# A language-model block on one core: VectorE takes 14 instead of 8 of the 32 final residual adds

## The chip, the cores and the metric

The kernel runs on one core of a Trainium2 chip. A core has five engines that run their own instruction streams and meet through semaphores: PE (TensorE, matrix products), DVE (VectorE), ACT (ScalarE), POOL (GpSimd) and SP (SyncE, which here only issues DMAs). 16 DMA engines move data between the device's memory (HBM) and the core's on-chip memory (SBUF). PE writes into PSUM, 8 banks of 128 partitions x 512 f32. The metric is the device time of one launch in microseconds (us), the median of several runs.

## The reference

Four sequences of 512 tokens, 1024 features. A low-rank embedding, one attention layer with 8 heads, and a feed-forward layer whose weights are int4 numbers with one scale for every 128 inputs:

```python
h = _L0_tok_ref(x, A, B)
h = h + attn(_layernorm(h), Wqk_w, Wqk_b, Wv_w, Wv_b, Wo_w, Wo_b)
h = h + ffn(_layernorm(h), gate_q, gate_s, up_q, up_s, down_q, down_s)
# ffn, I = 3584 rows in the middle, groups of G = 128:
Wg, Wu, Wd = dequant(gate_q, gate_s), dequant(up_q, up_s), dequant(down_q, down_s)
intermediate = silu(x @ Wg.T) * (x @ Wu.T)
return intermediate @ Wd.T
```

The last `h +` is what the change touches: the output of the feed-forward layer is added to the residual `h`, 2048 tokens x 1024 features in f32.

## The kernel before

After embedding, attention and layer norm (until about 281 us) the feed-forward layer runs to the end. It is cut into 56 cells (`CELLS`): 28 tiles of 128 middle rows, each for the two halves of the tokens. In a cell PE makes gate and up products (lines 1284 and 1285, PSUM banks 0 to 3), ScalarE scales and evaluates them, VectorE multiplies (lines 1007, 1012), GpSimd splits the result into two f16 parts (lines 526, 528), and PE multiplies it with the down weights (line 1271, banks 4 to 7, 16 products of 128 features x 512 tokens per cell). VectorE adds each of these, scaled, to the accumulator `acc` (line 996, `down_add`). `acc` lies feature-major, and it covers the SBUF of `hres`, so the residual rows were saved to HBM (`hkeep`) before.

`schedule` calls `slot(s, r, i)` on each engine: four slots written out, a loop of 12 x 4 slots, and then the rest, up to slot 57, written out. Slots 56 and 57 have no gate or up products any more. They hold the last 24 down products (PE lags by one to two cells) and the drain.

The drain has 32 half tiles x, each of 128 tokens x 512 features; `tail_tile(x)` gives token tile t and half j. x = 0 to 15 are token tiles 0 to 7, x = 16 to 31 are 8 to 15. For each x PE transposes four blocks of `acc` into PSUM bank x % 4 (`transpose_out`, line 1252, called Tx below). It waits at x = 0, 8, 16 and 24 for the accumulations that complete the accumulators it reads, and from x = 4 on for bank x % 4 to be emptied. Slot 56 has T0 to T15 between its 16 down products, slot 57 has T16 to T23 between the last 8, then T24 to T31.

Then the residual is added in one of two ways. Either ScalarE copies the bank to one of two staging buffers (line 720) and GpSimd adds that to the reloaded residual (line 578), or, where `dve_tile(x)` says so, VectorE adds straight from PSUM (line 1032, `out_add`). Both write in place in `htile(t)`: token tiles 0 to 4 lie in `wreg`, 5 to 7 in `sums`, 8 to 15 in `xT`. SP reloads these residual tiles from `hkeep` (lines 434 and 438, the last eight once PE no longer needs that part of `xT`), and issues one DMA of 256 KB for each finished half tile, strictly in the order of x (line 445), after a wait for GpSimd (`pool_out`) or VectorE (`dve_out`).

In VectorE's program `slot` runs the accumulations of a slot by q: first q = 14 and 15 of the slot before, then q = 0 to 13. PE's ring of four banks (`DRING`) lets it be four accumulations ahead of VectorE.

Of the kernel before, what the change touches and what calls it, by code (L numbers as in the profile page):

```python
# [16 lines left out]
def lm_tower_kernel(nc, ids, A_T, B_T, wqkv_T, qkv_b, wo_T, wo_b, gu_q, gu_s, dn_q, dn_s, out):  # L17


    NT = ids.shape[1]  # L20
# [21 lines left out]
    with ctx:  # L42
# [3 lines left out]
        def sem(name):  # L46
            return ctx.enter_context(nc.semaphore(name))
# [105 lines left out]
        def htile(t):  # L153

            if t < 5:
                return flat[:, (3 + t) * D:(4 + t) * D]
            if t < TB * 2:
                return sums[:, (t - 4) * D:(t - 3) * D]
            return xwords[:, (t - 2 * TB) * D:(t - 2 * TB + 1) * D]
# [3 lines left out]
        def bank(i, n=1):  # L163
            return banks[:, i, :] if n == 1 else banks[:, i:i + n, :]
# [87 lines left out]
        hkeep_in = sem("hkeep_in")  # L252
# [53 lines left out]
        CELLS = 2 * IT  # L306
# [14 lines left out]
        def has_cell(r):  # L321
            return 0 <= r < CELLS

        def gap_down(r, q):

            c = r - 2 if q < KD else r - 1
            if not has_cell(c):
                return None
            return c, (q + KD if q < KD else q - KD)

        def tail_tile(x):
            return x // 16 * 8 + x % 8, x // 8 % 2
# [3 lines left out]
            return (r - CELLS) * 16 + q  # L336

        def dve_tile(x):
            return x >= 16 and x % 2 == 1

        def dve_tiles(x):
            return sum(dve_tile(y) for y in range(x))
# [3 lines left out]
        def stand(eng):  # L346

            eng.sem_inc(waited, 1)
# [3 lines left out]
        def _(sp):  # L352
# [86 lines left out]
            for x in range(2 * NT):  # L439
                t, j = tail_tile(x)  # L440
                if dve_tile(x):
                    sp.wait_ge(dve_out, dve_tiles(x) + 1)
                else:
                    sp.wait_ge(pool_out, x - dve_tiles(x) + 1)
                sp.dma_start(out[t * P:(t + 1) * P, j * S:(j + 1) * S], htile(t)[:, j * S:(j + 1) * S])\
                    .then_inc(out_done, 16)
# [4 lines left out]
        def _(pool):  # L451
# [122 lines left out]
            for n, x in enumerate([x for x in range(2 * NT) if not dve_tile(x)]):  # L574
                t, j = tail_tile(x)
                hv = htile(t)[:, j * S:(j + 1) * S]
                pool.wait_ge(stage_made, n + 1)
                pool.tensor_tensor(hv, hv, stages(n), ALU.add).then_inc(pool_out, 1)  # L578
# [145 lines left out]
        def _(dve):  # L724
# [43 lines left out]
            for m in range(2):  # L768
                x = dve.tensor_reduce(smax[:, m:m + 1], gs[:, :, m, :], AX.XY, ALU.max, apply_absolute_value=True)
# [215 lines left out]
            def down_add(s, r, q):  # L985

                c, x = gap_down(r, q)
                h, blk, a = x // 2, x % 2, c // 2 % 2
                ps = bank(4 + q % DRING)
                av = acc[:, h, (c % 2 * 2 + blk) * S:(c % 2 * 2 + blk + 1) * S]  # L990
                sc = cur[:, a, 2 * KD + h:2 * KD + h + 1]
                dve.wait_ge(down_ps, (s - r + c) * HALVES + x + 1)
                if c < 2:
                    dve.tensor_scalar(av, ps, sc, None, ALU.mult).then_inc(down_added, 1)
                else:
                    dve.scalar_tensor_tensor(out=av, in0=ps, scalar=sc, in1=av, op0=ALU.mult, op1=ALU.add)\  # L996
                        .then_inc(down_added, 1)

            def slot(s, r, i):
                if has_cell(r - 1):  # L1000
                    a = (r - 1) // 2 % 2
                    if r % 2 == 1:
                        dve.wait_ge(cur_set, i + 1)
                        stand(dve)
                    for h in range(2):
                        dve.wait_ge(tanh_made, s * 2 - 1 + h)
                        dve.scalar_tensor_tensor(out=tz[:, h, :], in0=tz[:, h, :], scalar=1.0, in1=bank(h),  # L1007
                                                 op0=ALU.add, op1=ALU.mult).then_inc(m_made, 1)
                    for h in range(2):
                        dve.wait_ge(m_made, s * 2 - 1 + h)  # L1010
                        dve.wait_ge(up_ps, s * HALVES - 1 + h)
                        dve.scalar_tensor_tensor(out=tz[:, h, :], in0=tz[:, h, :],  # L1012
                                                 scalar=cur[:, a, 2 * KD - 1:2 * KD], in1=bank(2 + h),
                                                 op0=ALU.mult, op1=ALU.mult).then_inc(z_made, 1)

                for q in (14, 15):
                    if gap_down(r - 1, q):
                        down_add(s - 1, r - 1, q)
                for q in range(14):
                    if gap_down(r, q):  # L1020
                        down_add(s, r, q)
                    if r == CELLS + 1 and q < KD:
                        out_add(16 + q)

            def out_add(x):
                if x == 17:
                    dve.wait_ge(hkeep_in, 16 * NT)
                if dve_tile(x):
                    t, j = tail_tile(x)
                    hv = htile(t)[:, j * S:(j + 1) * S]  # L1030
                    dve.wait_ge(outT_ps, x + 1)
                    dve.tensor_tensor(hv, bank(x % 4), hv, ALU.add).then_inc(dve_out, 1)

            schedule(dve, slot)
            for x in range(24, 32):
                out_add(x)
# [314 lines left out]
```

## Time and profile before

| what | us |
|---|---|
| median of 3 runs | 1483.31 (1483.04 to 1485.75) |
| the profiled execution | 1482.25, its span 1480.4 |
| PE busy | 1391.1 (94%), 6571 matmuls |
| ScalarE busy | 1097.8 (74%) |
| VectorE busy | 970.3 (66%) |
| GpSimd busy | 372.3 (25%) |
| DMA moved | 82.09 MB, 55 GB/s on average |

The span is the time from the first to the last event of the profile. Shares of busy time are averages over all stages; of the last 1/40 of the span the page shows GpSimd at 8 tenths, where it has 2 in the slices before. The feed-forward cells take 20.7 us each; the drain begins at about 1443 us. All times below are us from the start of the span.

### The profile page before, as it was taken

The numbers are of one execution on the slowest core, as the hardware profiler recorded it, in microseconds if no ns is written. First come the engines' busy times: TensorE is split into PE (matmuls) and PEld (weight loads), VectorE is DVE, ScalarE is ACT, GpSimd is POOL, SyncE is SP. The second block draws the span as 40 slices with busy tenths as digits, with TensorE's granted clock in tenths as the row PEclk, the third lists the DMA queues.
The fourth block names the chain that finished last, engine by engine and source line by source line (L and its number), as shares of the span: only waits on it lengthen the run. The fifth ranks groups of instructions, "written<-read, shape, count | busy, mean of one in ns | idle before, by whom it ended". The sixth has DMA issues, their size and how long they took to land.

```text
span 1480.4 us, 20788 instructions
## 1 busy us (share of the span) xinstructions
PE 1391.1 (94%) x6571; PEld 628.5 (42%) x6571; DVE 970.3 (66%) x1429; ACT 1097.8 (74%) x1193; POOL 372.3 (25%) x493
## 2 busy tenths in 40 slices
PE   5568988799999999999999999999999999999997
PEld 2213334334444444444444444444444444444445
DVE  4648747347666676666666676666766667666666
ACT  1447858787787777877787777877778777877773
POOL 5311111122122221222212222222212222122218
PEclk7569999899999999999999999999999999999998
DMA  3770003310111101111011111111011110111226
GB/s 81 165 120 1 1 29 128 128 43 17 42 43 43 43 28 43 43 43 30 27 43 43 43 31 40 43 43 40 16 43 43 43 43 28 43 43 61 96 114 228
DMA packets 36018, 82.09 MB, mean 55 GB/s; under 512 B 6114, under 2 KB 16771, under 8 KB 35984
## 3 DMA queue, kind: packets, MB, share of 16 engines
q1 hardware_dynamic: 35376, 81.49, 17.7%
q0 software_dynamic: 512, 0.13, 0.1%
q8 instruction: 19, 0.31, 0.1%
q14 instruction: 15, 0.12, 0.0%
q10 hardware_dynamic: 96, 0.04, 0.0%
HBM read 61.37 MB, written 19.92 MB: 55 GB/s over the span
## 4 chain that ended last, share of the span: by engine, by line
PE 85%; ACT 5%; POOL 3%; DVE 2%; issue 2%; DMA 2%; SPq 0%; ACTq 0%; POOLq 0%; DVEq 0%
PE banks L1284 26%; PE banks L1285 26%; PE banks L1271 25%; PE banks L1164 2%; PE banks L1145 2%; ACT sums L707 1%; PE banks L1134 1%; PE banks L1227 1%; POOL wreg L578 1%; ACT hres L697 1%; ACT xT L652 1%; DMA qkd<-hres 1%; POOL xT L578 1%; ACT hres L649 1%; PE banks L1053 1%
## 5 line engine op out<-in xcount | busy, mean ns | idle before, releaser
L996 DVE SCALAR_TENSOR_TENSOR hres<-banks,cur,hres 128x512 f32<-128x512 f32 x864 | 630.6, 748 | 320.7 <-PE banks L1271 319.8
L1284 PE MATMUL banks<-xT,wreg 128*128 128x512 f16 x1792 | 681.0, 380 | 3.5 <-DVE xT L950 1.4
L1285 PE MATMUL banks<-xT,wreg 128*128 128x512 f16 x1792 | 680.7, 380 | 0.0
L667 ACT ACTIVATE banks<-banks,cur 128x1024 f32<-128x1024 f32 x392 | 426.5, 1088 | 159.9 <-PE banks L1285 159.3
L1271 PE MATMUL banks<-zT,wreg 128*128 128x512 f16 x1792 | 533.8, 380 | 0.0
L670 ACT ACTIVATE banks<-banks,cur 128x1024 f32<-128x1024 f32 x392 | 426.6, 1088 | 80.1 <-PE banks L1285 79.7
L1284 PEld LDWEIGHTS banks<-xT,wreg 128*128 128x128 f16 x1792 | 175.3, 98 | 228.6 <-DVE sums L1012 10.0
L1271 PEld LDWEIGHTS banks<-zT,wreg 128*128 128x128 f16 x1792 | 175.6, 98 | 206.4
L1285 PEld LDWEIGHTS banks<-xT,wreg 128*128 128x128 f16 x1792 | 175.7, 98 | 205.7 <-issue 1.6
L526 POOL CAST zT<-sums 128x512 f16<-128x512 f32 x112 | 68.6, 613 | 723.0 <-DVE sums L1012 723.0
L528 POOL TENSOR_TENSOR zT<-sums,zT 128x512 f16<-128x512 f32 x112 | 129.7, 1158 | 9.0
L931 DVE TENSOR_REDUCE nmax<-banks 128x2 f32<-128x1024 f32 x64 | 77.9, 1221 | 47.3 <-PE banks L1134 43.8
L1007 DVE SCALAR_TENSOR_TENSOR sums<-sums,banks 128x512 f32<-128x512 f32 x112 | 72.0, 684 | 49.0 <-ACT sums L676 49.0
L511 POOL CAST wreg<-qst 128x1024 f16<-128x1024 int32 x84 | 85.7, 1039 | 15.2 <-PE banks L1164 10.7
L1012 DVE SCALAR_TENSOR_TENSOR sums<-sums,cur,banks 128x512 f32<-128x512 f32 x112 | 78.4, 741 | 0.0
L1145 PE MATMUL banks<-xT 98*128 98x512 bf16 x128 | 54.0, 425 | 23.3 <-ACT hres L649 18.0
L676 ACT ACTIVATE sums<-banks,cur 128x512 f32<-128x512 f32 x112 | 70.5, 684 | 0.0
L649 ACT ACTIVATE hres<-banks 128x512 f32<-128x512 f32 x64 | 35.9, 598 | 19.7 <-DMA hres<-hres 15.7
L1134 PE MATMUL banks<-xT 96*128 96x512 bf16 x128 | 44.9, 439 | 2.6 <-ACT tab L625 2.0
L515 POOL COPY cur<-tab 128x24 f32 (+1 forms) x28 | 5.8, 206 | 151.8 <-issue 151.8
L649 ACT ACTIVATE wreg<-banks 128x512 f32<-128x512 f32 x64 | 36.2, 597 | 3.8 <-PE banks L1145 2.2
L498 POOL CAST nparts<-nmax 128x4 bf16<-128x4 f32 x32 | 7.6, 236 | 120.3 <-DVE nmax L931 120.3
(147 smaller groups left out, 609.2 us busy)
## 6 DMA issues: line engine op xcount, KB each, us to landing
qst<-gu_q SPq DMA_DIRECT2D x56, 512.0 KB, 3.2
qst<-dn_q SPq DMA_DIRECT2D x28, 512.0 KB, 4.6
hkeep<-hres SPq DMA_DIRECT2D x16, 512.0 KB, 2.6
xT<-qkd SPq DMA_DIRECT2D x36, 128.0 KB, 6.0
xT<-hkeep SPq DMA_DIRECT2D x8, 512.0 KB, 6.6
out<-xT SPq DMA_DIRECT2D x16, 256.0 KB, 3.1
qkd<-hres SPq DMA_DIRECT2D x8, 384.0 KB, 3.0
wreg<-hkeep SPq DMA_DIRECT2D x5, 512.0 KB, 7.0
```

The lines of the kernel that those rows point to most:

```text
L511: pool.tensor_copy(dst, qst[:, odd, :]).then_inc(cast_made, 1)
L528: pool.tensor_tensor(zT[:, z, 1, h, :], tz[:, h, :], zT[:, z, 0, h, :], ALU.subtract)\
L649: act.activation(exps(u - 2)[:, k, :], bank(4 + k % 2), ACT.Exp).then_inc(ex_made, 1)
L667: act.activation(bank(0, 2), bank(0, 2), ACT.Copy, scale=cur[:, a, k:k + 1])\
L670: act.activation(bank(2, 2), bank(2, 2), ACT.Copy, scale=cur[:, a, KD + k:KD + k + 1])\
L931: dve.reduce_max(nmax[:, u % 2, 2 * a:2 * a + 2], bank(2 * a, 2), AX.X, negate=True)\
L996: dve.scalar_tensor_tensor(out=av, in0=ps, scalar=sc, in1=av, op0=ALU.mult, op1=ALU.add)\
L1012: dve.scalar_tensor_tensor(out=tz[:, h, :], in0=tz[:, h, :], scalar=cur[:, a, 2 * KD - 1:2 * KD], in1=bank(2 + h), op0=ALU.mult, op1=ALU.m ...
L1145: pe.matmul(bank(4 + k % 2), kT[0:KM, u - 2, k * P:(k + 1) * P], qT[0:KM, u - 2, :], start=True, stop=True).then_inc(scoreT_ps, 1)
L1271: m = pe.matmul(bank(4 + q % DRING), wdn[:, ca, h * P:(h + 1) * P], zT[:, c % 2, zp, blk, :], start=(zp == 0), stop=(zp == 1))
L1284: pe.matmul(bank(2 * m + h), w, xT[:, 2 * p + h, k, 0, :], start=(k == 0), stop=False, skip_group_check=k > 0)
L1285: pe.matmul(bank(2 * m + h), w, xT[:, 2 * p + h, k, 1, :], start=False, stop=True, skip_group_check=k > 0)\
```

## The change

`dve_tile` selects more half tiles, and `slot` of VectorE calls `out_add` at more places, each behind the accumulation that has the same place in PE's program. Before, VectorE adds x = 17, 19, 21, 23, 25, 27, 29, 31. Now it adds 3, 7, 11, 15, 17, 19, 21, 23, 25, and 27 to 31. The other engines' programs follow from `dve_tile`: ScalarE and GpSimd handle 18 half tiles instead of 24, and SP and PE wait for the engine that has the half tile. The wait for the reloaded residual moves with VectorE's first half tile.

```diff
         def dve_tile(x):
-            return x >= 16 and x % 2 == 1
+            if x < 16:
+                return x % 4 == 3
+            return x % 2 == 1 or x >= 28
...
                 for q in (14, 15):
                     if gap_down(r - 1, q):
                         down_add(s - 1, r - 1, q)
+                    if r == CELLS + 1:
+                        out_add(q)
                 for q in range(14):
                     if gap_down(r, q):
                         down_add(s, r, q)
+                    if r == CELLS:
+                        out_add(q)
                     if r == CELLS + 1 and q < KD:
                         out_add(16 + q)
...
             def out_add(x):
-                if x == 17:
-                    dve.wait_ge(hkeep_in, 16 * NT)
                 if dve_tile(x):
+                    if dve_tiles(x) == 0:
+                        dve.wait_ge(hkeep_in, 16 * NT)
```

VectorE's program from the last product of gate and up to its end, before. Line 996 is an accumulation, line 1032 a residual add.

```order
L1007 SCALAR_TENSOR_TENSOR sums<-sums,banks 128x512 [waits tanh_made] x2
L1012 SCALAR_TENSOR_TENSOR sums<-sums,cur,banks 128x512 [waits up_ps,m_made] x2
L996 SCALAR_TENSOR_TENSOR hres<-banks,cur,hres 128x512 [waits down_ps] x20
L1032 TENSOR_TENSOR xT<-banks,xT 128x512 [waits outT_ps,hkeep_in]
L996 SCALAR_TENSOR_TENSOR hres<-banks,cur,hres 128x512 [waits down_ps] x2
L1032 TENSOR_TENSOR xT<-banks,xT 128x512 [waits outT_ps]
L996 SCALAR_TENSOR_TENSOR hres<-banks,cur,hres 128x512 [waits down_ps] x2
L1032 TENSOR_TENSOR xT<-banks,xT 128x512 [waits outT_ps]
L996 SCALAR_TENSOR_TENSOR hres<-banks,cur,hres 128x512 [waits down_ps] x2
L1032 TENSOR_TENSOR xT<-banks,xT 128x512 [waits outT_ps] x5
```

The same stretch now; these lines are two (accumulation, line 998) or six (residual add, line 1038) higher.

```order
L998 SCALAR_TENSOR_TENSOR hres<-banks,cur,hres 128x512 [waits down_ps] x6
L1038 TENSOR_TENSOR wreg<-banks,wreg 128x512 [waits outT_ps,hkeep_in]
L998 SCALAR_TENSOR_TENSOR hres<-banks,cur,hres 128x512 [waits down_ps] x4
L1038 TENSOR_TENSOR sums<-banks,sums 128x512 [waits outT_ps]
L998 SCALAR_TENSOR_TENSOR hres<-banks,cur,hres 128x512 [waits down_ps] x4
L1038 TENSOR_TENSOR wreg<-banks,wreg 128x512 [waits outT_ps]
L998 SCALAR_TENSOR_TENSOR hres<-banks,cur,hres 128x512 [waits down_ps] x4
L1038 TENSOR_TENSOR sums<-banks,sums 128x512 [waits outT_ps]
L998 SCALAR_TENSOR_TENSOR hres<-banks,cur,hres 128x512 [waits down_ps] x2
L1038 TENSOR_TENSOR xT<-banks,xT 128x512 [waits outT_ps]
...
L1038 TENSOR_TENSOR xT<-banks,xT 128x512 [waits outT_ps] x7
```

The residual adds of x = 3, 7, 11 and 15 now stand between accumulations that followed each other, with the wait on the reload (`hkeep_in`) at the first of them; the pattern for x = 17 to 23 is as before, and the last row is x = 23, 25 and 27 to 31.

SP's output DMAs of the first half, before:

```order
L445 DMA out<-wreg 128x512 [waits pool_out] x5
L445 DMA out<-sums 128x512 [waits pool_out] x3
L445 DMA out<-wreg 128x512 [waits pool_out] x5
L445 DMA out<-sums 128x512 [waits pool_out] x3
L445 DMA out<-xT 128x512 [waits pool_out]
```

And now:

```order
L447 DMA out<-wreg 128x512 [waits pool_out] x3
L447 DMA out<-wreg 128x512 [waits dve_out]
L447 DMA out<-wreg 128x512 [waits pool_out]
L447 DMA out<-sums 128x512 [waits pool_out] x2
L447 DMA out<-sums 128x512 [waits dve_out]
```

The order of the DMAs is the same; every fourth waits for VectorE instead of GpSimd.

## Rows read from the trace of the kernel before

**Rows 1.** Chain of waits, 1437 us to the end: start, us, engine and line.

```profile
1444.95 0.60 ACT sums L720
...
1445.69 6.19 POOL wreg L578 x5
...
1465.42 8.61 POOL xT L578 x7
1474.04 1.22 POOLq L42
```

**Rows 2.** Instructions of line 578: duration in ns, min/median/max.

```profile
L578 POOL TENSOR_TENSOR wreg<-wreg,sums x10: 1257/1269/1279, 1445.7 to 1460.5; 128x512 f32<-128x512 f32 x10
```

**Rows 3.** SP timeline, a wait of SP, an issue group of the DMA view.

```profile
1466.68 3.29 SPq L445 DMA_DIRECT2D out<-xT  x6
...
1469.14 3.85 SPq L445 DMA_DIRECT2D out<-xT  x6
...
1473.03 3.80 SPq L445 DMA_DIRECT2D out<-xT  x6
...
SPq L42 <- DMA out<-xT: 3.2, 1, 3.2
...
out<-wreg SPq DMA_DIRECT2D x10, 256.0 KB, 2.0
```

**Rows 4.** Windows: PE, PEld, DVE, ACT, POOL, PE clock, DMA share, GB/s.

```profile
1460.00:1465.00 5.00, 4.39 (x25) 2.40 (x26) 4.12 (x6) 2.39 (x4) 5.00 (x5) 1.00 0.56 210
...
1468.00:1472.00 4.00, 3.41 (x31) 3.22 (x30) 3.05 (x6) 2.08 (x4) 4.00 (x4) 1.00 1.03 380
1472.00:1473.00 1.00, 0.49 (x5) 0.25 (x3) 0.82 (x2) 0.37 (x2) 1.00 (x2) 1.00 0.79 295
1473.00:1478.00 5.00, 0.00 (x0) 0.00 (x0) 0.22 (x1) 0.51 (x1) 2.26 (x2) 0.71 1.02 383
```

**Rows 5.** DMA queues, packets, MB, share: 1469 to 1470.8, then 1478.8 to 1480.1.

```profile
q8 instruction: 1, 0.02, 3.0%
...
q1 hardware_dynamic: 17, 0.02, 4.7%
```

**Rows 6.** ScalarE timeline: start, us, operation, [idle before, releaser].

```profile
1469.47 0.60 ACT L720 ACTIVATE sums<-banks 128x512 f32<-128x512 f32 x1 [0.90 <-PE banks L1252]
```

**Rows 7.** PE timeline: T3, T4, its next down product, T5, T13, T24 on.

```profile
1447.12 0.94 PE L1252 MATMUL banks<-identf,hres 128*128 128x128 f32 x4
...
1448.33 0.60 PE L1252 MATMUL banks<-identf,hres 128*128 128x128 f32 x4
1448.77 0.59 PE L1271 MATMUL banks<-zT,wreg 128*128 128x512 f16 x2
1449.20 0.60 PE L1252 MATMUL banks<-identf,hres 128*128 128x128 f32 x4
...
1456.34 0.65 PE L1252 MATMUL banks<-identf,hres 128*128 128x128 f32 x4
...
1468.78 3.71 PE L1252 MATMUL banks<-identf,hres 128*128 128x128 f32 x32 [0.59 <-DVE hres L996]
```

**Rows 8.** VectorE timeline, x = 21, the last accumulations, x = 23, x = 25.

```profile
1466.06 0.75 DVE L996 SCALAR_TENSOR_TENSOR hres<-banks,cur,hres 128x512 f32<-128x512 f32 x1 [0.32 <-PE banks L1271]
1466.73 0.68 DVE L1032 TENSOR_TENSOR xT<-banks,xT 128x512 f32<-128x512 f32 x1
1467.32 1.40 DVE L996 SCALAR_TENSOR_TENSOR hres<-banks,cur,hres 128x512 f32<-128x512 f32 x2
1468.64 0.68 DVE L1032 TENSOR_TENSOR xT<-banks,xT 128x512 f32<-128x512 f32 x1
1469.91 0.69 DVE L1032 TENSOR_TENSOR xT<-banks,xT 128x512 f32<-128x512 f32 x1 [0.59 <-PE banks L1252]
```

**Rows 9.** The last reloads: SP timeline; DMA view of 1415 to 1440; windows.

```profile
1419.27 3.87 SPq L438 DMA_DIRECT2D xT<-hkeep  x8
...
xT<-hkeep SPq DMA_DIRECT2D x8, 512.0 KB, 6.6
...
1432.00:1435.00 3.00, 3.00 (x16) 1.35 (x15) 1.56 (x3) 2.42 (x3) 0.00 (x0) 1.00 0.00 0
```

## The prediction

> **What bounds the kernel now.** I read the chain of waits from its end first [rows 1]. The last 30 us are one engine: after ScalarE's first copy at 1444.95, GpSimd's residual adds of line 578 follow without a gap from 1445.69, 24 of them, to 1475.3. An add lasts 1.27 us alone [rows 2]; in the row of seven one starts every 1.23 us (8.61/7). So the profile names GpSimd. The span ends only at 1480.4, 5.1 us after its last add, and a single output transfer lands in 2.0 us [rows 3]. The windows say why [rows 4]: up to 1465 the DMA engines are half busy (share 0.56, 210 GB/s: one 256 KB half tile per GpSimd add), but from 1468 to 1478 their share is about 1.0 at 380 to 383 GB/s, with one short dip (1472 to 1473). In that stretch the SP queue issues 12 half tiles back to back, 0.64 us each [rows 3], instead of waiting for adds. So the tail has two stages: GpSimd is late until about 1467, then the output queue carries 16 half tiles in one stream. 256 KB at 383 GB/s is 0.684 us. Check: half tile 16 is issued at 1466.68 [rows 3], it lands 2.0 later, 15 more take 15 x 0.684 = 10.3: 1478.9. The last lands at 1480.1 (issue done at 1476.83, plus the wait of 3.2 [rows 3]), 1.2 later. The trace shows why [rows 5]: an instruction fetch (3.0% of 16 engines over 1.8 us, 0.86 us) sat on one DMA engine inside the stream, and at the end (1478.8 on) 4.7% x 16 x 1.3 = 1.0 us of packets are left, the work of one engine. From the landing to the end of the span there are 0.3 us.
>
> **The first half of the drain.** Numbers x are the half tiles, Tx the PE transposes into PSUM. Removed: 6 of the 24 GpSimd adds and 6 ScalarE copies (0.60 us each [rows 6]); added: 6 VectorE adds. x = 3, 7, 11, 15 fall in the first half. Per four half tiles the engines then need:
> GpSimd 3 x 1.23 = 3.69; PE 4 x 0.87 = 3.48 (a down-projection pair and a Tx take 0.44 + 0.43 [rows 7]); VectorE 4 x 0.67 + 0.61 = 3.29 (0.67 from an accumulation's start to the next start where work is ready, 0.61 from a residual add's to the next [rows 8]). So GpSimd still sets the first half, but four half tiles take 3.69 instead of 4.92. One small wait comes: T4 is at 1448.33, hand-offs are 0.70 from Tx to ScalarE (1468.78 to 1469.47 [rows 6, 7]) and 0.74 from there to GpSimd (1444.95 to 1445.69 [rows 1]), so GpSimd's fourth add starts at 1449.77 instead of 1449.38. Nine adds later it starts x = 16: 1449.77 + 9 x 1.23 = 1460.84, done 1462.1. Before, x = 16 is issued at 1466.68: 4.6 us earlier. This is not the gain yet.
>
> **The second half.** PE is no longer held by the drain of its PSUM banks: T13 stays at 1456.34 [rows 7], T15 comes at 1456.34 + 2 x 0.87 = 1458.08. VectorE's add of x = 15 starts at 1458.78. From there VectorE is the slowest: 4 residual adds (15, 17, 19, 21) and the last 8 accumulations before the one of x = 23, 4 x 0.61 + 8 x 0.67 = 7.8, per two half tiles 1.95 against 1.74 on PE and 1.23 on GpSimd. The last accumulation ends at 1466.6. Every T from T24 on reads accumulators that it completes, as now: its start to T24 is 1467.99 to 1468.78 = 0.79 [rows 7, 8]. T24 comes at 1465.9 + 0.8 = 1466.7, 2.1 us earlier. ScalarE starts at 1467.4, GpSimd at 1468.15, x = 24 is ready at 1469.4. GpSimd's last add (x = 26) ends at 1468.15 + 1.23 + 1.27 = 1470.65. VectorE's last: T27 at 1466.7 + 3 x 0.43, add at 1468.7, then 4 x 0.61 + 0.69: x = 31 done at 1471.8. All engines are done 3.5 us earlier than now.
>
> **The outputs.** Half tiles 16 to 23 are ready between 1462.1 and about 1467.4, 5.3 us for 8 x 0.684 = 5.5 us of transfers, so the queue is nearly empty by 1469.4. Then x = 24 to 31 follow within 2.4 us, faster than they can be carried. The end is a stream of 8 half tiles instead of 16: 1469.45 + 2.0 + 7 x 0.684 = 1476.25, plus 0.3: the span would be 1476.6. The instruction fetch: it sits before 1470.7, while PE is near T28 (1468.78 + 4 x 0.43 = 1470.5). If it belongs to PE's program, whose instruction count doesn't change, it moves with PE by 2.1 us, to about 1468.4, on the tail of half tile 23, and the pause before x = 24 (first bytes some 0.8 us after the issue) absorbs it. I take 0.2 us for hand-offs that my rows round off: gain 3.6 us. The bounds: 4.6 if VectorE keeps up with PE's 1.74 (four pairs, 4 x 0.21 = 0.8, on the 3.8 of the sum); 1.7 if the fetch stays in the last stream (0.9) and VectorE works at its unpipelined 0.75 and 0.69 us (8 x 0.08 + 4 x 0.08 = 1.0).
> Of the transfer rate the trace shows 383 GB/s over 5 us [rows 4]. The Trainium skill, "DMA: Bandwidth & Descriptors", Specifications, gives about 358 GB/s as the limit of HBM for one core; by that a half tile is 0.73 us and the last stream 7 x 0.05 = 0.35 us longer, a gain of about 3.3. The row disagrees with it and decides here.
>
> **The moved wait.** VectorE's wait for all reloaded residual tiles moves from x = 17 to x = 3, so what queues behind it are the accumulations from x = 4 on, and behind those PE, which is four accumulations ahead at most. It is asked for at about 1447.12 + 0.7 = 1447.8. The reloads are issued from 1419.27 on, each lands after 6.6 us, and no byte moves from 1432 to 1435 [rows 9]. 15 us of cover, so it costs nothing. GpSimd makes the same wait before its first add already. The SP queue still issues in the order of x; it waits for VectorE four times more in the first half, where VectorE is done before GpSimd's next. Before T3 nothing differs, and the main loop has the same instructions.
>
> **Rivals.** (a) The fetch falls into the last stream, or VectorE runs at its unpipelined pace: gain 2.6 to 2.8, a time of 1480.6. For it: nothing names the fetch's owner, and the pause that absorbs it is only about 1 us. (b) The output queue is the bound from x = 16 on without a pause: 1462.1 + 2.0 + 10.3 + 0.3 = 1474.7, gain 5.7, time 1477.6. For it: share 1.0 for 10 us. Against: x = 24 can't be ready before the last accumulation. (c) GpSimd's relief is swallowed entirely, because the transfers hide it: no change, 1483.3. For it: 5 us of the end are transfers. Against: their start depends on x = 16, or on x = 24, and both come earlier. (d) Slower: the moved wait is the mechanism. If the reloads landed later than 1447.8, VectorE and then PE would stand still, one for one. It eats the gain at 1451.4 and makes the kernel measurably slower from 1454.4; at a landing of 1456 the time would be 1487.9. The trace has them landed by 1432, in the same code ahead of it.
>
> **How the numbers follow.** The profiled execution took 1482.25 us, 1.85 over its span and 1.06 under the median 1483.31. The forecast is a profiled execution of 1478.65 and a median of 1483.31 - 3.6 = 1479.7. 0.2% is 2.97 us, about what a measurement of this kernel tells from no change; the forecast is only 0.6 us beyond it. Chances: forecast (gain 3.0 to 4.5) 0.54, (a) and mixtures of it 0.30, (b) 0.07, (c) 0.05, (d) 0.04. Faster is forecast and (b), 0.61; same is (a) and (c), 0.35; slower 0.04. The range runs from 1478.0 (gain 5.3, past the bound of 4.6 towards (b)) to 1482.6 (past the bound of 1.7, gain 0.7); (c), (d) and half of (b) are left out.
>
> **What would show it.** The profile after: GpSimd's line with 18 adds, back to back from 1449.8 to about 1462, with pauses after; VectorE without idle time from 1459 to 1467; T24 near 1466.7; DMA share about 0.75 in 1450 to 1460, 0.9 in 1463 to 1468, a short dip near 1470, then 1.0 to about 1476. Wrong if T24 comes later than 1467.5, if there is no dip, or if packets of one engine trail the end by 1 us again. VectorE idle in front of x = 3 would be (d).

## The result: 3.6 us faster, and the profile after

| | ratio to before | 95% interval | median, us | runs |
|---|---|---|---|---|
| first comparison | 0.9963 | 0.9950 to 0.9976 | 1478.72 (before 1483.96) | 6 |
| second comparison | 0.9976 | 0.9967 to 0.9984 | 1478.41 (before 1482.01) | 12 |

The change makes the kernel 0.24% faster in the second, longer comparison (3.6 us) and 0.37% in the first; the two intervals overlap from 0.9967 to 0.9976. The profiled execution took 1478.89 us with a span of 1477.1, against 1482.25 and 1480.4.

Runs of one kernel scatter by 3 to 6 us, and in the profiles much of that lies ahead of the change: T0, the first transpose of the drain, starts anywhere from 1441.6 to 1444.7 in kernels that are equal up to there. So below I measure the **drain**, from the start of T0 to the end of the span: 37.25 us before (1480.4 - 1443.15), 34.04 after (1477.1 - 1443.06), 33.85 in a second execution.

The chain of waits of the kernel after, last 13 us (start, us, what). It answers to [rows 1]:

```profile
1464.70 0.60 DVE xT L1038
1465.30 1.33 DVE hres L998 x2
1466.63 0.04 issue
1466.68 1.98 PE banks L1258 x16
1468.65 0.02 issue
1468.68 1.89 DVE xT L1038 x3
1470.56 0.60 DVEq L42
1471.16 0.60 DVE xT L1038
```

GpSimd has left the chain. VectorE leads to T24 and takes over again behind the transposes. But its last add ends at 1471.8 and the span at 1477.1: 5.3 us in which no engine works. The timelines of VectorE and GpSimd (start, us, line, operation, count, [idle before]):

```profile
1447.42 0.75 DVE L998 SCALAR_TENSOR_TENSOR hres<-banks,cur,hres 128x512 f32<-128x512 f32 x1 [0.96 <-PE banks L1277]
1448.09 0.69 DVE L1038 TENSOR_TENSOR wreg<-banks,wreg 128x512 f32<-128x512 f32 x1
...
1458.86 0.68 DVE L1038 TENSOR_TENSOR sums<-banks,sums 128x512 f32<-128x512 f32 x1
...
1449.56 1.27 POOL L580 TENSOR_TENSOR wreg<-wreg,sums 128x512 f32<-128x512 f32 x1 [0.22 <-ACT sums L722]
...
1460.66 1.27 POOL L580 TENSOR_TENSOR xT<-xT,sums 128x512 f32<-128x512 f32 x1
1462.11 1.28 POOL L580 TENSOR_TENSOR xT<-xT,sums 128x512 f32<-128x512 f32 x1 [0.18 <-ACT sums L722]
...
1468.04 2.51 POOL L580 TENSOR_TENSOR xT<-xT,sums 128x512 f32<-128x512 f32 x2 [1.20 <-ACT sums L722]
```

VectorE's first residual add (x = 3, 1448.09) starts right behind the accumulation ahead of it: the moved wait holds nothing up. GpSimd has its small gap at x = 4, starts x = 16 at 1460.66, and waits for ScalarE from then on. The windows of after, the same columns as [rows 4]:

```profile
1462.00:1465.00 3.00, 3.00 (x23) 2.26 (x22) 3.00 (x6) 0.72 (x3) 2.44 (x2) 1.00 1.03 383
1465.00:1468.00 3.00, 2.06 (x18) 1.75 (x17) 2.41 (x5) 1.10 (x2) 1.38 (x2) 1.00 0.78 294
1468.00:1469.00 1.00, 1.00 (x11) 1.00 (x10) 0.82 (x2) 0.60 (x1) 0.96 (x1) 1.00 1.06 381
1469.00:1470.00 1.00, 1.00 (x11) 1.00 (x10) 1.00 (x3) 0.00 (x0) 1.00 (x2) 1.00 0.12 33
1470.00:1475.00 5.00, 0.39 (x4) 0.15 (x2) 1.76 (x3) 0.00 (x0) 0.55 (x1) 0.99 0.99 369
1475.00:1477.00 2.00, 0.00 (x0) 0.00 (x0) 0.00 (x0) 0.00 (x0) 0.00 (x0) 0.50 0.37 140
```

Here is what the engines' rows don't show: output transfers at full rate to 1465, a pause at 1469 to 1470 (share 0.12) in front of x = 24, then a stream of eight half tiles that outlasts every engine.

### The profile page after: what moved, and what is told of

The parts are those of the page before. It is cut to its first block, busy times and chain, and to the rows that moved or that the text cites. A ratio compares the mean times of both kernels' runs of the same rounds, so it can differ in the third digit from the quotient of the medians.

```text
span 1477.1 us, 20776 instructions
## 1 busy us (share of the span) xinstructions
PE 1388.7 (94%) x6571; PEld 628.9 (43%) x6571; DVE 972.6 (66%) x1435; ACT 1093.9 (74%) x1187; POOL 364.7 (25%) x487
## 4 chain that ended last, share of the span: by engine, by line
PE 87%; ACT 5%; DVE 3%; issue 2%; DMA 2%; SPq 1%; POOL 0%; ACTq 0%; DVEq 0%
PE banks L1290 26%; PE banks L1277 26%; PE banks L1291 26%; PE banks L1170 2%; PE banks L1151 2%; ACT sums L709 1%; PE banks L1140 1%; PE banks L1233 1%; ACT hres L699 1%; ACT xT L654 1%; DMA qkd<-hres 1%; PE banks L1258 1%; PE banks L1059 1%; ACT hres L651 1%; DVE nmax L933 1%
## 5 line engine op out<-in xcount | busy, mean ns | idle before, releaser
L1151 PE MATMUL banks<-xT 98*128 98x512 bf16 x128 | 52.5, 415 | 24.3 <-ACT hres L651 17.3
```

Of the source, the lines that this page charges most:

```text
L1151: pe.matmul(bank(4 + k % 2), kT[0:KM, u - 2, k * P:(k + 1) * P], qT[0:KM, u - 2, :], start=True, stop=True).then_inc(scoreT_ps, 1)
```

## The experiments

Theory Q is that of the prediction: the end is a stream of outputs, and what matters is when it starts. Rival G is what the chain of waits of before says, that each GpSimd add removed is worth 1.23 us. All kernels are shown as edits of the changed kernel unless said otherwise.

**The changed kernel once more**, with nothing edited.

> The changed kernel once more, so that the other runs of this set have it on the same chip. In the two profiled executions the drain, from the first transpose T0 to the end of the span, takes 37.25 us before (1480.4 - 1443.15) and 34.04 now (1477.1 - 1443.06), 3.2 us less; the medians differ by 5.2 us, with an interval of 3.6 to 7.4. If the drain is all that changed, this comparison gives 3.2 us (ratio 0.9978) and the drain of this execution is 34.0 again; if something outside the drain changed too, the ratio stays at 0.996 and T0 comes earlier than 1443 or the drain is shorter than 33.5.

Ratio 0.9976 (0.9967 to 0.9984), drain 33.85. The drain accounts for it: 3.4 us of drain, 3.6 us of median. T0 came no earlier than 1443. The larger gain of the first comparison is scatter by this.

**Only the first half.**

```diff
-            return x % 2 == 1 or x >= 28
+            return x % 2 == 1
```

> Only the four VectorE adds of the first half are kept (x = 3, 7, 11, 15); x = 28 and 30 go back to ScalarE and GpSimd. Theory Q (the end is a stream of 8 outputs that starts when x = 24 is ready): x = 24 is not touched, x = 30 is ready near 1473.1, before the queue comes to it, so the drain is 34.0 as in the changed kernel, and 28 and 30 are worth nothing. Rival G (GpSimd's number of adds sets the end, as the chain of waits of before says): two more adds of 1.23 us, drain 36.5.

Ratio 0.9981 (0.9972 to 0.9989), median 1479.15 against 1478.41 for the whole change, intervals overlapping. The drain of its profile was 32.70, shorter than 34.0, which neither theory expected. The reason is no work of GpSimd's. The windows behind T0, first of the changed kernel, then of this one:

```profile
1444.00:1448.00 4.00, 4.00 (x18) 2.83 (x17) 2.08 (x3) 1.68 (x3) 3.16 (x3) 0.57 0.09 31
```

```profile
1442.00:1446.00 4.00, 4.00 (x30) 2.98 (x28) 3.17 (x6) 1.57 (x3) 3.08 (x4) 1.00 0.02 6
```

The column before the last two is PE's granted clock. In the execution of the changed kernel it was 0.57 there (mostly the lower level, 1.2 GHz), in this one 1.00 (2.4 GHz), and PE got 30 matmuls done instead of 18. T4 comes 3.5 us behind T0 instead of 5.2. The low clock costs the changed kernel's drain 1.1 to 1.4 us (below), so by an estimate this drain would have been 33.8 to 34.1 with it, as Q has it. The changed kernel's own drain in executions at full clock is 32.57 and 32.85 (both below), so x = 28 and 30 on VectorE are worth nothing that can be told. Its chain of waits nevertheless ends on GpSimd:

```profile
1464.22 0.61 ACT sums L722
1464.90 3.74 POOL xT L580 x3
1468.64 1.22 POOLq L42
```

That engine stops last, at 1469.9, but the span ends at 1474.3: behind it the queue still has 4.4 us of transfers.

**Only the second half.**

```diff
             if x < 16:
-                return x % 4 == 3
+                return False
```

> Only x = 28 and 30 are moved to VectorE; the first half is as before. Theory Q: the outputs of x = 16 to 31 are one stream from x = 16, which is as late as before, so the drain stays at 37.0 to 37.3 and the median within 0.5 us of before. Rival G: two adds of 1.23 us less, drain 34.8.

Ratio 1.0007 (0.9999 to 1.0016), drain 37.38. Two adds less on GpSimd are worth nothing, as Q has it and against G.

**The queue itself**, in the kernel after and in the one before (there from x = 16 on). Part of the output is left out in both:

```diff
-                sp.dma_start(out[t * P:(t + 1) * P, j * S:(j + 1) * S], htile(t)[:, j * S:(j + 1) * S])\
+                w = S if x < 24 else S // 2
+                sp.dma_start(out[t * P:(t + 1) * P, j * S:j * S + w], htile(t)[:, j * S:j * S + w])\
```

> The changed kernel, with only the left half of each output written for x = 24 to 31 (128 KB instead of 256 KB; the other half is left out). Theory Q: the last stream then takes half as long and the end is set by the adds: x = 31 is ready at T0 + 28.8, its DMA lands some 1.8 us later, drain 31.0 to 31.5. Rival G/V (the adds set the end and the transfer hides in a fixed time): drain 33.5 to 34.

> The kernel before, with only the left half written for x = 16 to 31. If the outputs of 16 to 31 are one stream that is late by itself, the end falls back on GpSimd's last add, T0 + 32.1, plus two issues and a landing: drain 34.3 to 34.8 instead of 37.25, so 2.5 to 3 us of the drain before were the queue's, behind GpSimd's last add. Rival G: GpSimd alone sets the end, drain 36.8 to 37.3.

Drains 32.17 (after) and 34.79 (before), one execution each. With smaller transfers 1.8 and 2.5 us disappear although no engine does less, so the adds alone don't set the end in either kernel. Before, it came out as expected. After, at least 0.7 us less came out than I had expected (32.17 against 31.0 to 31.5): SP issues the eight DMAs 0.37 to 0.86 us apart, and what is left is its own pace and that of the adds.

**x = 24 and 26 on VectorE too.**

```diff
-            return x % 2 == 1 or x >= 28
+            return x % 2 == 1 or x >= 24
```

> As the changed kernel, with x = 24 and 26 on VectorE too, so VectorE adds all of 24 to 31. Theory Q: x = 24 is ready 0.69 us after VectorE starts on it, at about 1468.1, instead of 1469.3 by way of ScalarE and GpSimd, and the last stream starts 1.2 us earlier: drain 32.8. VectorE's last add ends near 1472.4 instead of 1471.8, which doesn't matter under Q. Rival V (the end is set by VectorE's last add plus a fixed time): the drain grows by 0.6, to 34.6.

Ratio 0.9977 (0.9968 to 0.9985), drain 33.83: no gain, and no loss of 0.6 either. x = 24 was ready at 1467.7, 24.99 us behind T0, where the changed kernel has it ready at 26.25 (1468.04 + 1.27, T0 at 1443.06). But the transfers did not start earlier. SP's instructions of line 447 (ns, min/median/max) and its DMA queues' view of 1466 to 1470 (packets, MB, share of 16 engines) show a suspect:

```profile
L447 SPq DMA_DIRECT2D out<-xT x16: 332/448/1555, 1461.6 to 1472.8; - x16
```

```profile
q8 instruction: 1, 0.02, 2.5%
```

The issue of x = 24 took 1.55 us instead of 0.33 to 0.65. While it ran, a 16 KB instruction fetch ran on one DMA engine (2.5% of 16 engines over 4 us, 1.6 us). In this kernel the first packets of x = 24 went at T0 + 27.2, as in the changed kernel. That left theory F: the fetch belongs to PE's program, and a DMA issued while it runs can be held up.

**Moving the fetch.** Semaphore increments at the start of PE's program shift all its later fetches. PE is not idle for as long there as I had supposed: T0 comes at 1456.14 with 112 of them and at 1474.65 with 240, and the ratios to before are 1.0046 (1.0031 to 1.0060) and 1.0190 (1.0174 to 1.0206). So only the drain is read.

```diff
+            for _ in range(112):
+                stand(pe)
             pe.wait_ge(ident_step, 4)
```

> VectorE adds all of x = 24 to 31, and 112 PE instructions are put ahead, so that by theory F the fetch of the tail comes 112 PE instructions (about 10 us) earlier, near T0 + 14 to 16, where the DMA engines are half idle. The same adds without the shift gave a drain of 33.83, no gain, with the issue of x = 24's DMA lasting 1.55 us while the fetch ran. Theory F: that issue is back at 0.33 to 0.45 us, and the 1.2 us come out: drain 32.6 to 32.9. Rival N: x = 24 on VectorE is worth nothing, drain 33.8.

Drain 32.36 (33.83 without the shift; I had expected 32.6 to 32.9), fetch at T0 + 14.8 instead of T0 + 24.6. SP's issues of line 447 in that kernel:

```profile
L447 SPq DMA_DIRECT2D out<-xT x16: 332/332/456, 1475.0 to 1485.3; - x16
L447 SPq DMA_DIRECT2D out<-wreg x10: 332/334/1261, 1460.0 to 1471.3; - x10
```

The long issue moved with the fetch, to x = 12, where it costs nothing, and 1.5 us came out: the first packets of x = 24 went at T0 + 26.0 instead of 27.2, and the other 0.3 us are one DMA engine less late at the end (below). F is borne out for the owner, since instructions of PE alone moved the fetch, and for the price in this kernel.

> The changed kernel with 240 semaphore increments more at the very start of PE's program, where PE is idle. Theory F: the 16 KB instruction fetch of the tail belongs to PE's program and comes every 256 instructions, so it now comes 16 PE instructions (two transposed half tiles, 0.9 us) later than in the changed kernel, near T0 + 26.3 instead of T0 + 25.4, when the last output stream starts. It blocks an output DMA there: drain longer by 0.5 to 1.2 us, 34.6 to 35.2. Rival N (the fetch is another engine's, or its place is of no account): fetch at T0 + 25.4 or drain 33.9 to 34.1.

This one missed. Here 240 instructions stand at the start. The fetch came at T0 + 24.4 in an execution at full clock (T4 at T0 + 3.5), the drain was 32.85, and the longest issue near it took 0.66 us. The other execution at full clock, that of the first half alone, has its fetch at T0 + 24.3 and a drain of 32.70. Against the drain of 34.0 nothing can be read from this, since the clock differs. The like of it is the filled kernel below, at full clock too, with 32.57; but its fetch, at T0 + 21.5, lies in the output stream as well, so the difference of 0.3 us is not the price of a fetch. Over all 13 profiled executions, an issue began while the fetch ran, or just ahead of it, in nine. In seven it was held up by 0.8 to 1.4 us (before and three variants of it, x = 24 on VectorE, the shift by 112, and the filled gap below), and in each of them it ended 0.2 to 0.4 us after the fetch had ended. In two (this one and the first half alone) the issue of x = 24 took its usual 0.33 us inside the fetch, and the next, of x = 25, took 0.66 and 0.55 us and ended 0.4 us after the fetch. Why x = 24 got through there stays open. Two more executions (the changed kernel and its half outputs) have an issue that meets only the last 0.15 us of a fetch; it took 0.33 us.

**Filling PE's gap.** PE waits 2.4 us for T0. Theory C: that pause is why its clock falls. Matmuls whose result is never read fill it:

```diff
                 if x == 0:
+                    pe.wait_ge(m_made, 2 * CELLS - 1)
+                    for _ in range(10):
+                        pe.matmul(bank(0), wdn[:, 1, 0:P], zT[:, 0, 0, 0, :], start=True, stop=True)
                     pe.wait_ge(z_made, 2 * CELLS)
```

> The changed kernel with 10 matmuls of 128x512 into bank 0, whose result is never read, in the 2.4 us in which PE waits for T0. Theory C: that idle time is why PE's granted clock falls to 0.5 for some 3 us behind T0 in most executions (T0 to T4 takes 5.2 us, but 3.5 in the one execution whose clock stayed at 1.0, with a drain of 32.7 instead of 34). With the gap filled, T0 to T4 takes 3.5 us in each execution and the drain is 32.4; the median gains 1 to 1.6 us on the changed kernel. Rival: the clock falls for another reason; T0 to T4 stays at 5.2 us and the drain at 34.0.

> The same 10 matmuls in the kernel before the change. Theory C together with the reading that GpSimd sets the first half there: GpSimd starts its adds at the same time and none of them waits for T, so 1.6 us of earlier transposes are worth nothing: T0 to T4 3.5 us, drain 37.2, ratio 1.000. Rival: PE's pace is on the path of before too: drain 35.6.

| | T0 to T4 | T0 to T24 | drain | ratio |
|---|---|---|---|---|
| before | 5.18 | 25.63 | 37.25 | |
| before, gap filled | 3.50 | 25.64 | 37.34 | 1.0002 (0.9992 to 1.0012) |
| after | 5.19 | 23.62 | 34.04, 33.85 | 0.9976 (0.9967 to 0.9984) |
| after, gap filled | 3.50 | 21.93 | 32.57 | 0.9972 (0.9963 to 0.9982) |
| after, shift by 240, gap not filled | 3.50 | 21.94 | 32.85 | 1.0190 (1.0174 to 1.0206) |

With the gap filled the clock was 1.00 behind T0 (window of the filled kernel, then of the filled kernel before):

```profile
1441.00:1446.00 5.00, 4.78 (x33) 3.37 (x32) 4.18 (x7) 1.45 (x3) 4.08 (x5) 1.00 0.02 5
```

```profile
1444.00:1448.00 4.00, 3.78 (x28) 2.95 (x28) 3.06 (x6) 1.09 (x2) 3.08 (x4) 1.00 0.01 4
```

Before the change the low clock costs nothing, because GpSimd comes later than PE anyway: its last add ends at T0 + 32.1 with the gap filled and without. After it, the low clock costs 1.7 us at T24 and 1.4 us of drain against the filled kernel, 1.1 against the execution at full clock that was not filled. The medians (1477.35 and 1478.41) point the same way, but the intervals of the ratios overlap. The filling also moves the fetch forward, to T0 + 21.5, where it held up x = 21 by 1.0 us.

The ending is another one at full clock. In the profile after, only 14 GB/s flow between T0 + 26 and T0 + 27, the pause in front of x = 24. In the filled kernel no microsecond from T0 + 19 to T0 + 31 has less than 291 GB/s: the outputs of x = 16 to 31 are one stream there.

**Both together**: x = 24 to 31 on VectorE, and the gap filled with 40 matmuls of 128x128, 80 instructions, which also move the fetch forward.

```diff
+                    for _ in range(40):
+                        pe.matmul(bank(0)[:, 0:P], wdn[:, 1, 0:P], zT[:, 0, 0, 0, 0:P], start=True, stop=True)
```

> The two gains together, without the instructions at the start: VectorE adds all of x = 24 to 31, and PE's gap ahead of T0 is filled with 40 matmuls of 128x128 (80 instructions), which also bring the fetch of the tail some 7 us earlier, to about T0 + 17. Theory (Q, F and C together): T0 to T4 3.5 us, T24 at T0 + 21.9, no issue above 0.6 us near x = 24, drain 32.4 - 1.6 = 30.8 to 31.2, a median 2.5 to 3 us under the changed kernel. Rival: with T24 that early the outputs of x = 16 to 23 are not carried away yet, the stream is continuous from x = 16 and the drain is 32.0 to 32.4. Rival N: the x = 24 part is worth nothing, drain 32.6.

Drain 31.52, the shortest of all; T4 at T0 + 3.5, T24 at T0 + 21.93, fetch at T0 + 16.5, no issue over 0.65 us. Ratio to before 0.9965 (0.9952 to 0.9977), median 1477.96, against 0.9976 and 1478.41 for the change. I had expected 2.5 to 3 us less in the median; 0.5 us came out, and the intervals overlap, since T0 itself scatters by 3 us. The windows of this kernel:

```profile
1463.00:1465.00 2.00, 2.00 (x16) 1.51 (x15) 2.00 (x4) 0.60 (x1) 2.00 (x3) 1.00 0.96 359
1465.00:1475.00 10.00, 4.76 (x38) 3.94 (x36) 7.22 (x12) 0.60 (x1) 2.19 (x2) 0.91 1.02 383
```

The pause in front of x = 24 is gone here too, and the outputs of x = 16 to 31 are one stream from about T0 + 19. So the expected drain of 30.8 to 31.2 was missed; it is the rival ending that I had named there, 0.5 us shorter than I had put it. Against the filled kernel (32.57) 1.05 us are gone; 0.7 us of that is the trailing DMA engine, shown in the next section.

## Why the prediction was right, and where it was not

The forecast was 1479.7 and a gain of 3.6; the medians are 1478.7 and 1478.4, the gains 5.2 and 3.6. Its steps, against the profile after:

- **The first half.** GpSimd's fourth add at 1449.77, measured 1449.56; x = 16 started at 1460.84, measured 1460.66. 1.23 us per add, three per four half tiles, held.
- **The second half.** VectorE's add of x = 15 at 1458.78, measured 1458.86; T24 at 1466.7, measured 1466.68; its last add done at 1471.8, measured 1471.8. VectorE had no idle time from 1458.86 to 1467.2, and its chain is what sets T24, as forecast.
- **The outputs.** A pause in front of x = 24 and then eight half tiles at 383 GB/s was forecast, the pause at 1469 to 1470 and 369 GB/s on average over 1470 to 1475 were measured. This holds for the low clock of this execution, as said above. The Trainium skill's figure of 358 GB/s ("DMA: Bandwidth & Descriptors", Specifications) is passed here too: 383 over 10 us in the last kernel.
- **The moved wait** cost nothing: no idle time in front of x = 3.
- **The span**: 1476.8 forecast, 1477.1 measured.
- **The instruction fetch: the step that was sized wrongly.** I had it at 1468.4, 0.86 us long, and absorbed whole by the pause. It came at 1468.1, took 1.44 us, and was not absorbed whole. At the end of the kernel after, one DMA engine still works alone for 0.6 us, packet by packet at 33 GB/s (DMA view of 1474.6 to 1477.1, 40 equal slices):

```profile
GB/s 426 295 459 393 426 295 361 426 361 393 360 426 360 393 426 393 295 197 66 0 33 33 33 33 0 33 33 0 0 0 0 0 0 0 0 0 0 0 0 0
```

  The same view of the last kernel, 1474 to 1476.4, where the fetch lies ahead of x = 16:

```profile
GB/s 341 376 376 376 376 307 444 512 239 444 410 444 273 410 444 307 341 512 273 410 410 444 307 410 273 69 0 0 0 0 0 0 0 0 0 0 0 0 0 0
```

  I take the time from the start of the last 128 packets of 2 KB, one half tile, to the end of the last. It is 0.8 us in the three executions whose fetch lies ahead of the last stream or at its head (the two at T0 + 15 to 17, and before with the gap filled), 1.1 to 1.3 in the three where it lies just ahead of the pause (after, twice, and x = 24 on VectorE), and 1.5 to 1.7 in the five where it runs inside the stream. The pause takes up about half of the fetch, not all. Of the 0.3 to 0.5 us that remain, 0.2 stood in my sum for hand-offs, so the span came out closer than its steps. That a fetch costs a whole microsecond more where it holds up an issue was in no step of mine, though the trace of before has one: my 0.64 us per issue [rows 3] was a mean of 3.85 us over six, and one of these six, x = 23, took 1.26 us beside the fetch, where the others took 0.33 to 0.45.
- **What I didn't see at all** is the clock. The sum took T0 to T4 from the rows of before [rows 7], at the low clock, and the profiled execution after happened to have it too. In an execution at full clock (T0 to T4 in 3.5 us: 2 of the 10 whose gap was left as it was) the same sum gives 1.7 us less at T24.

Of the rivals, (c), that the transfers hide it all, describes the second half alone (1.0007) and falls with the first half alone (0.9981). (b), one stream from x = 16 without a pause, is what the executions at full clock and the last kernel show, though no median here reached its gain of 5.7 us. (a) is half true, above. (d) did not occur; a late reload wasn't tried.

## What to carry to other kernels

The chain of waits names the engine that stops last, not the transfer queue behind it: where the span ends several microseconds after the last instruction and the DMA share is 1.0, ask which output starts the last unbroken stream, and work on that one. Here four adds in the first half brought T24 2.0 us earlier, and two at the end moved nothing. Work taken off the bounding engine makes what it had covered visible: a low clock on PE that cost nothing before costs 1.1 to 1.4 us now. And where runs scatter ahead of the change, measure the stretch that changed from its own first event.

## What the hardware showed that I had not expected

- A DMA's issue on SP can last 1.2 to 1.8 us instead of 0.33 when it begins while PE's program is being fetched (seven of nine executions); it then ends 0.2 to 0.4 us after the fetch.
- The fetch of 16 KB takes 0.88 to 1.6 us of one DMA engine. Its place follows PE's instruction count: 112 instructions more at the very start moved it from T0 + 24.6 to T0 + 14.8, 1.4 ms later. Inside a saturated output stream it left one DMA engine 0.7 to 0.9 us behind the others at the end.
- After 2.4 us without a matmul PE's granted clock was near 0.57 over the 4 us behind T0 in eight of ten executions; with a gap of 0.14 to 0.22 us, in three kernels, it stayed at 1.00, and so it did, unexplained, in two executions with the full gap.
